# Releasing the loads of x by the second value projection of the preceding strip, in a window-attention and Hartley-layer kernel

### What is the reference?

```python
def _L0_conv_ref(x, ...):
    q, k = jnp.split(conv1x1(x, qk_w, qk_b), 2, axis=1)
    v = conv1x1(x, v_w, v_b)
    qw, kw, vw = (to_windows(q), to_windows(k), to_windows(v))
    attn = jax.nn.softmax(jnp.einsum('ntc,nsc->nts', qw, kw) * SCALE, axis=-1)
    ow = jnp.einsum('nts,nsc->ntc', attn, vw)
    attn_out = conv1x1(from_windows(ow, B, H, W), out_w, out_b)
    gap = x.mean(axis=(2, 3))
    se = jax.nn.relu(gap @ se1_w.T + se1_b)
    gate = jax.nn.sigmoid(se @ se2_w.T + se2_b)
    attn_out = attn_out * gate[:, :, None, None]
    ms = jax.nn.relu(conv3x3(x, ms1_w) + ms1_b[None, :, None, None])
    x1 = x + attn_out + conv1x1(ms, ms2_w, ms2_b)
    tn = layernorm over channels of x1, times ln_g, plus ln_b
    return x1 + (jax.nn.gelu(tn @ fc1_w.T + fc1_b) @ fc2_w.T + fc2_b)

def _L1_conv_ref(x, w1):
    x_ht = dht_2d(x)
    out_ht = zeros; out_ht[:, :, :20, :20] = compl_mul2d(x_ht[:, :, :20, :20], w1)
    y = gaussian_smoothing_4d(dht_2d(out_ht) / (H * W))
    return y * mask
```

### What was edited?

`load` issues the transfers of strip s into `xt`. Its wait is for a count: `x1_ok[1]` counts finished residuals (second half) and `v_ps[1]` finished second value projections. `done` is the count of the strip that used the same buffer before, so `done + 1` is the strip between the two. `gap_piece`, called right behind each `load` on the same engine, is not edited.

```diff
             def load(pair, s, done, par, first=False, last=False):
 
                 if done is not None:
-                    sp.wait_ge(x1_ok[1], done)
+                    sp.wait_ge(v_ps[1], done + 1 if isinstance(done, int) else sp.snap(done + 1))
                 if first:
                     sp.dma_start(xt[par][:, 0, :], zrow[:]).then_inc(x_in[par], 16)
                     sp.dma_start(xt[par][:, 1:ROWS, :], x_pair[pair, :, 0:ROWS - 1, :]).then_inc(x_in[par], 16)
```

### Where does the old version spend its time?

The page is one execution under the profiler, slowest core; times in us unless marked ns, Lnnn a source line. Parts: engine busy times, 40 slices in busy tenths (PEclk is TensorE's granted clock), DMA queues, the critical chain, the costliest instruction groups (busy, mean ns, idle before and its releaser), DMA issues. The chain is left out here.

```text
span 5290.2 us, 282287 instructions
## 1 busy us (share of the span) xinstructions
PE 4648.6 (88%) x127202; PEld 2736.5 (52%) x127202; DVE 3121.3 (59%) x12792; ACT 2750.8 (52%) x4580; POOL 1582.4 (30%) x1335
## 2 busy tenths in 40 slices
PE   0898998999999998999989898999999999735998
PEld 0555555555555555555555455555555555415766
DVE  0565665666666665666666665666666666516333
ACT  4555555555555555555555555555555555301444
POOL 2332332333333332333333333333333333200000
PEclk9999999999999999999999999999999999866999
DMA  8122122222222222222222222221111111291999
GB/s 282 66 85 83 67 85 83 82 71 85 83 75 86 77 85 83 85 80 72 85 76 78 81 85 70 80 69 54 54 54 54 54 51 54 86 298 71 339 340 337
DMA packets 286328, 553.36 MB, mean 105 GB/s; under 512 B 14864, under 2 KB 229296, under 8 KB 270448
## 3 DMA queue, kind: packets, MB, share of 16 engines
q1 hardware_dynamic: 198608, 480.00, 26.0%
q10 hardware_dynamic: 84768, 55.06, 4.2%
q0 software_dynamic: 1792, 0.52, 0.2%
HBM read 358.30 MB, written 176.16 MB: 101 GB/s over the span
## 5 line engine op out<-in xcount | busy, mean ns | idle before, releaser
L504 POOL TENSOR_TENSOR rstd<-vare,minus_half 128x16 f32<-128x16 f32 x256 | 742.8, 2902 | 2556.3 <-DVE vare L703 2556.3
L778 PE MATMUL bank<-xt,conv_w 64*32 64x512 f32 (+1 forms) x18432 | 1113.0, 594 | 2.6 <-issue 1.5
L721 DVE SCALAR_TENSOR_TENSOR x<-bank,x_b,xt 128x512 f32<-128x512 f32 x512 | 360.8, 746 | 763.3 <-PE bank L778 763.3
L712 DVE SCALAR_TENSOR_TENSOR act_h<-bank,rstd,ffn_b 128x64 f32<-128x64 f32 x4096 | 797.6, 276 | 6.7 <-PE bank L778 5.3
L690 DVE BATCH_NORM_STATS2 stats<-x1t 128x6 f32<-128x64 f32 x4096 | 544.0, 211 | 250.2 <-ACT x1t L584 174.2
L668 DVE TENSOR_REDUCE mx<-bank 128x8 f32<-128x512 f32 x512 | 329.9, 686 | 541.7 <-PE bank L778 541.7
L571 ACT ACTIVATE hid<-bank,conv_b 128x512 f32<-128x512 f32 x256 | 162.1, 684 | 914.8 <-PE bank L778 914.8
L508 POOL TENSOR_TENSOR prob<-prob,rden 128x512 f32<-128x512 f32 x512 | 518.5, 1045 | 356.3 <-DVE rden L684 356.3
L778 PEld LDWEIGHTS bank<-xt,conv_w 64*32 64x32 f32 x18432 | 377.0, 105 | 416.7 <-issue 385.7
L778 PE MATMUL bank<-xw,g_w 128*128 128x512 f32 x1024 | 575.4, 667 | 17.9 <-POOL xw L512 17.9
L584 ACT ACTIVATE x1t<-bank 128x512 f32<-128x512 f32 x512 | 277.9, 594 | 449.3 <-PE bank L778 449.3
(11 more groups left out here) (142 smaller groups left out, 6577.5 us busy)
## 6 DMA issues: line engine op xcount, KB each, us to landing
xt<-in_x SPq DMA_DIRECT2D x240, 640.0 KB, 5.0
out<-stage SPq DMA_DIRECT2D x256, 512.0 KB, 8.1
xg<-in_x SPq DMA_DIRECT2D x96, 1024.0 KB, 8.2
mode_columns<-zs ACTq DMA_DIRECT2D x256, 160.0 KB
work<-mode_columns SPq DMA_DIRECT2D x40, 1024.0 KB, 11.1
xs<-in_x SPq DMA_DIRECT2D x8, 4096.0 KB, 20.1
w<-in_w ACTq DMA_DIRECT2D x2, 6400.0 KB, 56.5
xt<-in_x SPq DMA_DIRECT2D x8, 1152.0 KB, 5.4
```

The source lines that it names most:

```text
L504: pool.tensor_tensor(rstd[:, q], vare[:, q], minus_half[:], ALU.pow).then_inc(rstd_ok[q], 1)
L712: last = v.scalar_tensor_tensor(out=act_h[:, q, h, a * C:a * C + C], in0=bank[B_F[q][a]][:, h * C:h * C + C], scalar=rstd[:, q, h, a:a + 1 ...
L721: last = v.scalar_tensor_tensor(out=x1[:, :, at], in0=bank[B_A[q][k]][:].rearrange("c (h w) -> c h w", h=WS), scalar=x1_b[:], in1=xt[par][ ...
L778: return p.matmul(o, l, r, start=start, stop=stop, skip_group_check=True)
```

### How long did it take before?

| what | value |
|---|---|
| median of 3 runs | 5308.08 us (5301.49 to 5311.23) |
| profiled execution, its own time | 5293.02 us |
| span of the profile | 5290.2 us, granted TensorE clock 0.956 |
| busy | PE 88%, DVE 59%, ACT 52%, PEld 52%, POOL 30% |
| DMA queue q1 (loads, output): packets, MB, share of 16 engines | 198608, 480.00, 26.0% |
| DMA queue q10 (84768 packets), with the store of mode columns | 55.06 MB, 4.2% |
| DMA issues of xt halves | 240 of 640.0 KB, 5.0 us to landing |
| DMA issues of xg | 96 of 1024.0 KB, 8.2 us to landing |

### Did it help?

Change in run time: +3.0%.

The kernel takes 5463.11 us (median of 4 runs, 5450.46 to 5473.1) where the kernel before takes 5304.78 us beside it: ratio 1.0299, 95% interval 1.0268 to 1.0329, some 158 us slower. The prediction was 5440 us, 5335 to 5530, so the time lies inside the range, a little above the likeliest case.

The account below looks back on a forecast made before the run. TensorE, busy nearly without a break, was taken to bound the kernel by its order of work and few waits. Added to 5308 us, 1.4 us in each of 96 strips, 134 us, gave 5440 us, range 5335 to 5530 (8 in 10).

Parts of the forecast that it names:

- The step that carried the sum: ScalarE's in-order sum over late xg delays the convolution's ReLU: 1.4 us in each of 96 strips, 134 us in all.
- the store's share of the DMA engines: Loads now share DMA engines with the mode-column store: 1.7 us per strip, making the delay 1.9 us; 1.4 us taken.
- Passed on whole by TensorE's order: Main loop: TensorE's wait for the ReLU's `hid` has no slack, so the 134 us reach the kernel time whole.
- The xt halves are not the danger: Late xt halves do no harm: GpSimd next copies xt late in the strip, needed only a strip's end later.
- No slowdown if xg lands in 7.0 us: Fastest landing, undisturbed by the store: chain 10.4 us, under 11.4, time stays 5308 us; chance of the same 0.09.

### Why the time rose, and what the prediction had right

**The main cause.** The loads now start at the end of the second value projection, and the piece of the next image behind them lands so late that ScalarE's sum over it ends after the convolution. The ReLU, in order behind the sum, is late, TensorE waits for it, and its granted clock falls behind the wait. With the sum alone moved out of the ReLU's way, and every transfer left as the change has it, the slowdown fell from 2.99% to 1.27%, that is by about 91 of 158 us (1.72% of 5304.78 us); the same move without the change made 0.18%, so it is no gain of its own. The two profiled executions, with the change and with the sum moved, are 118.6 us apart, and their mean granted clocks are 0.939 and 0.952.

**The step that carried the sum: the piece arrives too late for the ReLU.** Right in kind. The forecast was 1.4 us of delay in each of 96 strips, 134 us, all of it waiting. The waits for the ReLU's output rose by only 53.6 us, from 52.6 to 106.2. The term mis-sized was the number of strips: 42 hold long waits, of 0.6 to 2.8 us. In these the sum ended 1.39 us (mean) behind the convolution, just the delay forecast. In each of the other 53 with such a sum, TensorE had stalled between the projection and the ReLU, 2.5 us in the mean, so that its own way to the convolution's end took 14.8 us in place of 11.4 and gave the sum time; the forecast had no such stalls. Within the delay two errors offset each other: the store's share of the DMA engines was put at 1.7 us, while the median landing rose by 0.6, from 8.2 to 8.8 us; and the piece was issued 2.0 us behind the projection in the 42 strips, not 1.5.

**Passed on whole by TensorE's order.** It passed on more than the whole. Behind a wait of 2.80 us the granted clock was 0.51 for 14 us of full work, and 64 transposes took 1.98 us in place of 1.16. The clock fell so behind 11 of the 42 long waits, 133 us in all, and did not behind the others: a wait of 1.79 us is among the 11, and one of 2.71 us is not. At half the clock 133 us cost an estimated 66, which with the 53.6 us of added waits makes 120, close to the 118.6 us between the two profiled executions. The profiled execution with the change was the longest of its four; by the medians it is about 91 us. The Trainium skill, page "TensorE: Matmul & The Clock Gate", section "HAM oscillation — how this bites in real kernels", tells of a kernel whose waits for DMA, longer than those here, let the clock fall, so that the work behind each starts cold. In kind this trace agrees, with 0.51 behind a wait of 2.80 us for ScalarE and 1.00 ahead of it; but behind 31 of 42 such waits the clock did not fall.

**The xt halves are not the danger.** Wrong, and this is the step that the prediction lacked. With the xt halves alone released late, the piece of the next image early, and no long wait for the ReLU, the kernel was still 1.71% slower. The second cause, as far as the traces show it: TensorE's stalls of kind "issue", in which it waits for nothing that the profile names, hardly grow with the change (259.8 to 272.6 us), but move from the value projections and scores to the feed-forward products and the convolution, where the loads now fly. There they stand ahead of the convolution, TensorE's largest group: 1113.0 us of convolution became 1209.2, and it stayed at 1210.8 with the sum out of the way. Of the convolution's time 106.7 us now ran at the low clock, where none did before; at half the clock that is an estimated 53 of the 96 us. The rest is not taken apart here; short pauses inside the convolution, which its records cover, are the likely place. The value projections and scores gained back only 22 us (643.3 to 621.5), the column sums behind them 24 (493.7 to 469.6). With the sum out of the way, the convolution's 97.8 us, less 43.5 us for these gains, and 8.0 us of added idle time make 62.3, where the profiled span is 62.0 us over that before. This accounts for what stays, 1.27%; up to 0.35 of it could be the moved sum's own cost.

**What the stalls wait for.** TensorE's instructions come by a DMA queue of their own, which the page lists as "q8 instruction", 1013 transfers with 16.60 MB, 16 KB each. Of the 89 issue stalls over 1.2 us in the main loop after the change, 82 have the end of such a transfer inside them, and three quarters of all 89 end 1.2 to 1.52 us behind the last one; before it was 73 of 86, and 1.2 to 1.48 us. So these stalls are, for nearly all that the trace shows, waits for instructions. That loads in flight are what delays these transfers is shown by place only: before the change 190.9 of the 223.4 us of these stalls fall in the time in which x loads are in flight (issued and not landed), a quarter of the main loop; after it only 143.9 of 237.3 us do, with 26%. When the loads were split into two bursts stalls stood at both. By volume it is weak: with the xg pieces cut to an eighth in the kernel before, the issue stalls went from 259.8 to 227.2 us only. So the link between the loads and the stalls is not shown beyond their moving together. What else sets their length was not tried. The Trainium skill, page "Runtime: NRT & Kernel Launch", section "Instruction fetch mechanics", has the instructions fetched in 16 KiB blocks by a DMA queue that the sequencer drives, at a cost that is mostly hidden. The block size agrees; wholly hidden the fetches are not here, with 260 us of stalls in 5290.

**No slowdown if xg lands in 7.0 us.** It did not happen: the fastest landing was 7.7 us. It would not have been enough either: released late with the xt halves as before, xg landed in 5.4 us and held no ReLU, and the kernel was 1.69% slower, with 306.4 us of issue stalls in place of 259.8.

**The total.** The main mechanism was foreseen, but that 5440 us came so near to 5463 us is luck: a term that was too large, 134 us of waits, stood in for two that were missing, the clock behind the waits and the stalls moved to the convolution.

### What carries over to other kernels?

When a load's release moves, follow everything queued behind it on the same engine up to the instruction that uses it, and then what stands in order behind that user; here the piece behind the edited load held the ReLU, which made 1.72 of the 2.99 points. Look as well at where the transfers will fly: here TensorE's issue stalls moved with the loads, and a stall ahead of dense matmuls could cost its own length and then the low clock on them. Price a wait on TensorE with the work behind it, and by many strips, not by one: here the clock fell behind 11 of 42 long waits.

### What was not expected of the hardware?

The issue stalls kept nearly their sum when all loads moved together (259.8 and 272.6 us), and rose when the loads were split into two bursts (289.5 and 306.4 us).

Whether the clock falls behind a wait did not follow from the wait's length alone: it fell behind one of 1.79 us and not behind one of 2.71 us.

At the low clock the records of matmuls lengthen by different shares, a 64x64 product from 218 to 311 ns and a convolution matmul from 592 to 1057, but the records of pipelined matmuls overlap: in a batch of 64 products the starts go from 15.0 to 26.6 ns apart, a larger share than the records. And a convolution that was never at the low clock before the change has 1060 of its 18288 main-loop matmuls start there after it.
